# Transformer block with adaptive layer norm: row maxima in three single PSUM banks, four banks for exponentials, new job orders

### What is the reference?

```python
def reference(L0_attn_x, L0_attn_WQ, L0_attn_WK, L0_attn_WV, L0_attn_WO, L0_ffn_W1, L0_ffn_b1, L0_ffn_W2, L0_ffn_b2, L0_c, L0_wmod):
...
        scores = jnp.einsum('bhqd,bhkd->bhqk', Q, K) / jnp.sqrt(jnp.float32(dk))
        causal = jnp.tril(jnp.ones((S, S), dtype=bool))
        scores = jnp.where(causal, scores, NEG)
        m = jnp.max(scores, axis=-1, keepdims=True)
        e = jnp.exp(scores - m)
        attn = e / jnp.sum(e, axis=-1, keepdims=True)
        out = jnp.einsum('bhqk,bhkd->bhqd', attn, V)
        out = jnp.swapaxes(out, -3, -2).reshape(*x.shape[:-1], -1)
        return out @ WO.T
...
        h1 = jnp.einsum('gmh,goh->gmo', xg, W1) + b1[:, None, :]
        h2 = jnp.einsum('gmo,gho->gmh', h1, W2) + b2[:, None, :]
...
    x = L0_attn_x
    mod = (_silu(L0_c) @ L0_wmod).reshape(L0_c.shape[0], 6, 1, -1)
    sa, ca, ga, sb, cb, gb = (mod[:, 0], mod[:, 1], mod[:, 2], mod[:, 3], mod[:, 4], mod[:, 5])
    ga = (2 * (ga >= 0) - 1) * jnp.maximum(jnp.abs(ga), 0.25)
    gb = (2 * (gb >= 0) - 1) * jnp.maximum(jnp.abs(gb), 0.25)
    h = _layernorm(x, axis=-1) * (1 + ca) + sa
    x = x + ga * _L0_attn_ref(h, L0_attn_WQ, L0_attn_WK, L0_attn_WV, L0_attn_WO)
    h = _layernorm(x, axis=-1) * (1 + cb) + sb
    x = x + gb * _L0_ffn_ref(h, L0_ffn_W1, L0_ffn_b1, L0_ffn_W2, L0_ffn_b2)
    return x
```

### What was edited?

An M job now fills one bank with the scores of one head of a pair (or two heads of the same x side by side, where the width is at most 256), so that there are 320 units in place of 160. The banks for maxima are three single ones and those for exponentials and projections four. VectorE reduces one head at a time also off the diagonal, where it took both heads of a pair in one instruction. After the last M job the jobs that VectorE reads have two banks, since the third then holds products with the values. All five order strings are new: that of TensorE has 160 more M jobs and no N jobs, and that of VectorE 160 more R jobs. The last half's sums are added to the residual in two instructions in place of one. The matmuls that nobody reads stay 16 in the first units, and those at the end write another bank.

```diff
 O_RING = 3
 Q_RING = 8
 K_RING = 8
-M_RING = 2
-E_RING = 3
+M_RING = 3
+E_RING = 4
 TERMS = 48
 UNIT_AT = 62
 EXP_K = 64
...
     units = []
     for t in range(HALF // P):
         if c:
-            units += [(p, t, 0, HALF, (e,), False) for e in range(2)]
+            units += [(p, t, 0, HALF, (e,), False, x) for e in range(2) for x in range(2)]
         width = P * (t + 1)
-        units += [(p, t, c, width, e, True) for e in (((0, 1),) if width <= HALF // 2 else ((0,), (1,)))]
+        units += [(p, t, c, width, e, True, x) for e in (((0, 1),) if width <= HALF // 2 else ((0,), (1,))) for x in range(2)]
     return units
 
 
...
 PE_ORDER = """
-GvMMvaaNvMMMNvNrmMEEMEEENqqEMNqqEENVrMEEqqEMMGMEvvMEENVEENVrENEEVNEvNEvqqNENEVEEEMVEEMaEMVVrEMEE
-NEPMNPENEMEVNEEPMEENPNVENEEVEENVraMENVVENEEEMEVEEMVEENqqNEEVEEMENqqNEEVENMEEVEEMEMEVEEENNavvNEEV
...
+GvMMMvMaMMvMMMMaMMvMMMMrmMEMMMEEEMqMMqMMqqMMEEEMrVMEMEEMqMMqMEMEGMMEMvvEMEMMEVMErVEMEMVEMEEMEMvv
+MMqEMMqMMVEMEMMEVMEEMMEaEMMEEVrVMMPMMMPMEMEMEVMEMEEMPMMMEPMMVEMMEEEVMMaMVrMMEEMEEVVMEEMMEqqMEEMV
+MMEEEMVEMqqMEMMVMMaMEEMVEMEMEMVMEEMMEEEMVMEEMMEEMvMMvMMrVMMEEEqMMaqMMMVEMEEMVMEVEMMvMMMvEMMEVEMM
...
 
     count, jobs = {}, []
     for job in order.replace("\n", ""):
-        name = "M" if job == "N" else job
-        item, piece = divmod(count.get(name, 0), PIECES.get(name, 1))
-        count[name] = count.get(name, 0) + 1
-        jobs.append((job, item + FIRST_ITEM.get(name, 0), piece))
+        item, piece = divmod(count.get(job, 0), PIECES.get(job, 1))
+        count[job] = count.get(job, 0) + 1
+        jobs.append((job, item + FIRST_ITEM.get(job, 0), piece))
     return jobs
 
 
 PE_JOBS = jobs_in(PE_ORDER)
 ACT_USES = [(job, item) for job, item, piece in PE_JOBS if job in TO_ACT and piece == 0]
-DVE_USES = [("M" if job == "N" else job, item) for job, item, piece in PE_JOBS if job in TO_DVE + "N" and piece == 0]
+DVE_USES = [(job, item) for job, item, piece in PE_JOBS if job in TO_DVE and piece == 0]
 ACT_SLOT = {use: i for i, use in enumerate(ACT_USES)}
 DVE_SLOT = {use: i for i, use in enumerate(DVE_USES)}
 SIDE_ACT = [use for use in ACT_USES if use[0] != "E"]
 SIDE_DVE = [use for use in DVE_USES if use[0] != "M"]
+LAST_MAX = max(i for i, use in enumerate(DVE_USES) if use[0] == "M")
+DVE_BANK = [i % M_RING if i <= LAST_MAX else (i - LAST_MAX - 1) % (M_RING - 1) for i in range(len(DVE_USES))]
+
+
+def reads_before(slot, bank):
+
+    return max((i for i in range(slot) if DVE_BANK[i] == bank), default=-1) + 1
 
 
 def read_by_act(job, item):
...
 EARLY_CHUNKS = 4
 FIRST_PASSES = 4
 FIRST_LOADED = 16 * 8
-FILLED_UNITS = range(2, 10)
+FILLED_UNITS = range(4, 20)
 
 
 def low_count(i):
...
                 return wmod_norm[:, dh, D * which + oh:D * which + D:DH]
             return rest_cols(which, dh, P * oh, P)
 
-        ps_max = ps("ps_max", [P, 2 * M_RING, HALF])
+        ps_max = ps("ps_max", [P, M_RING, HALF])
         ps_exp = ps("ps_exp", [P, E_RING, HALF])
         ps_out = ps("ps_out", [P, HALF])
 
...
             return ps_exp[:, ACT_SLOT[job, item] % E_RING, :]
 
         def dve_bank(job, item):
-            return ps_max[:, 2 * (DVE_SLOT[job, item] % M_RING), :]
+            return ps_max[:, DVE_BANK[DVE_SLOT[job, item]], :]
 
         def aT_bank(i):
             return ps_max[:, i, :] if i < 2 else act_bank("a", i)
 
-        def dve_banks(job, item):
-            first = 2 * (DVE_SLOT[job, item] % M_RING)
-            return ps_max[:, first:first + 2, :]
-
         def qk_bank(i):
-            return ps_exp[:, i, :] if i < 3 else ps_out[:, :] if i < EARLY_CHUNKS else act_bank("q", i)
+            return ps_exp[:, i, :] if i < EARLY_CHUNKS else act_bank("q", i)
 
         def v_bank(i):
             return act_bank("v", i)
 
         def mod_bank(norm):
-            return ps_max[:, 3, :] if norm == 0 else dve_bank("m", 1)
+            return ps_max[:, 2, :] if norm == 0 else dve_bank("m", 1)
 
         def gate_bank(b):
             return act_bank("G", b)
...
 
         def last_out_bank(i):
 
-            return (ps_max[:, 3, :], ps_out[:, :])[i]
+            return (ps_max[:, M_RING - 1, :], ps_out[:, :])[i]
 
         LAST = 2 * B - 1
+
+        def last_sums(i):
+
+            return dve_bank("w", i)[:, 0:D], last_out_bank(i % 2)[:, 0:D]
 
         def residual(half):
 
...
             sem(n) for n in ("cexp_done", "silu_step", "rep_done", "mod_ps", "mod_ev"))
         gate_step, gated = (sem(n) for n in ("gate_step", "gated"))
 
-        smax_ps = [sem(f"smax_ps{x}") for x in range(2)]
+        smax_ps = sem("smax_ps")
         sexp_ps = [sem(f"sexp_ps{x}") for x in range(2)]
         act_filled, dve_filled, act_read, dve_read = (
             sem(n) for n in ("act_filled", "dve_filled", "act_read", "dve_read"))
...
                 else:
                     pe.wait_ge(early_low, s + 1)
 
-            def take_dve_banks(job, item):
+            def take_dve_bank(job, item):
                 s = DVE_SLOT[job, item]
                 if s >= M_RING:
-                    pe.wait_ge(dve_read, s - M_RING + 1)
-                elif s == 0:
-                    pe.wait_ge(aT_ev, 2)
+                    pe.wait_ge(dve_read, reads_before(s, DVE_BANK[s]))
+                elif s < 2:
+                    pe.wait_ge(aT_ev, s + 1)
                 else:
                     pe.wait_ge(mod_ev, 1)
+
+            def take_last_bank():
+
+                pe.wait_ge(dve_read, reads_before(len(DVE_USES), M_RING - 1))
 
             def rows_of(x, rows):
                 return slice(64 * x, 64 * x + rows)
 
-            def scores_for_max(i, tiles):
-                p, t, half, width, evens, diagonal = MAX_UNITS[i]
+            def scores_for_max(i):
+                p, t, half, width, evens, diagonal, x = MAX_UNITS[i]
                 b, c, g = pass_at(p)
                 if i == 0 or MAX_UNITS[i - 1][0] != p:
                     if p < FIRST_PASSES:
...
                             pe.wait_ge(keys_loaded[4 * b + g // 2], 32)
                         if c:
                             pe.wait_ge(keys_loaded[4 * b + 2 + g // 2], 32)
-                take_dve_banks("M", i)
-                first = 2 * (DVE_SLOT["M", i] % M_RING)
+                take_dve_bank("M", i)
+                rows = rows_of(x, UNIT_AT)
                 for e in evens:
                     at = width * e if len(evens) > 1 else 0
-                    for x in tiles:
-                        rows = rows_of(x, UNIT_AT)
-                        last = nc.tensor.matmul(ps_max[:, first + x, at:at + width],
-                                                q_stack[rows, p % Q_RING, e, P * t:P * t + P],
-                                                k_stack[rows, 4 * b + g, e, HALF * half:HALF * half + width],
-                                                start=True, stop=True)
-                        if e == evens[-1]:
-                            last.then_inc(smax_ps[x], 1)
+                    last = nc.tensor.matmul(dve_bank("M", i)[:, at:at + width],
+                                            q_stack[rows, p % Q_RING, e, P * t:P * t + P],
+                                            k_stack[rows, 4 * b + g, e, HALF * half:HALF * half + width],
+                                            start=True, stop=True)
+                last.then_inc(smax_ps, 1)
 
             def scores_for_exp(i):
                 n, x, evens, width = EXP_SLOTS[i]
...
                     pe.wait_ge(act_read, read_by_act("v", 4 * b + 2 * c + 1))
                     if p > 0:
                         pe.wait_ge(o_copied, p)
-                    else:
-                        pe.wait_ge(early_low, EARLY_CHUNKS)
                     if p == PASSES - 1:
-
-                        pe.wait_ge(dve_read, read_by_dve("M", len(MAX_UNITS) - 1))
+                        take_last_bank()
 
                 parts = [(ps_out[:, :], 0, HALF, steps_of(p))] if p < PASSES - 1 else [
                     (last_out_bank(i), HALF // 2 * i, HALF // 2 * (i + 1), STEPS_OF_TOKENS[i]) for i in range(2)]
...
 
                 if dh == 0:
                     pe.wait_ge(divided, 2 * LAST + 1)
-                    take_dve_banks("w", i)
+                    take_dve_bank("w", i)
                     pe.wait_ge(gated, 5 * (LAST // 2) + 2)
                 else:
                     pe.wait_ge(dve_read, read_by_dve("z", i % 2))
                     pe.wait_ge(dve_read, read_by_dve("z", 2 + i % 2))
                 for t in range(2):
                     at = P * (2 * (i % 2) + t)
-                    last = nc.tensor.matmul(dve_banks("w", i)[:, t, 0:D], o_num[:, LAST % 2, dh, at:at + P],
+                    last = nc.tensor.matmul(last_sums(i)[t], o_num[:, LAST % 2, dh, at:at + P],
                                             wo_gated[:, dh, :], start=(dh == 0), stop=(dh == DH - 1))
                 if dh == DH - 1:
                     last.then_inc(dve_filled, 1)
...
 
             values_begun = False
             for job, item, piece in PE_JOBS:
```

(95 more changed lines are left out.)

### What did one profiled run look like?

One profiled execution on the slowest core, in us unless ns is written; L12 is line 12 of the kernel. 1 busy time (PEld: TensorE's weight loads), 2 busy tenths in 40 slices (PEclk: granted clock), 3 DMA queues, 4 the chain that ended last, 5 costly groups with the idle time before them and its releaser, 6 DMA issues.

```text
span 288.7 us, 6452 instructions; the slowest of 8 cores (283.4 to 288.7 us)
## 1 busy us (share of the span) xinstructions
PE 281.2 (97%) x2117; PEld 124.7 (43%) x2118; DVE 245.1 (85%) x752; ACT 201.6 (70%) x419; POOL 127.7 (44%) x209
## 2 busy tenths in 40 slices
PE   8999999999999999999999999999999999999995
PEld 2656535445543244324333243352324323554674
DVE  5868999999899999888999999989898997056692
ACT  2233276786389978698879899988788788698321
POOL 5113336496291573144225648441250347617740
PEclk9998999899899999899999999999999999999999
DMA  6925173675622136325315712445211030103104
GB/s 134 320 86 163 56 229 108 165 206 159 174 63 74 39 89 180 104 90 147 95 56 116 224 53 76 130 100 134 72 42 57 5 126 0 40 21 94 36 3 145
DMA packets 29461, 30.41 MB, mean 105 GB/s; under 512 B 7028, under 2 KB 24436, under 8 KB 29428
## 3 DMA queue, kind: packets, MB, share of 16 engines
q1 hardware_dynamic: 28468, 29.26, 35.9%
q10 hardware_dynamic: 960, 0.74, 0.8%
HBM read 17.55 MB, written 10.60 MB: 98 GB/s over the span
## 4 chain that ended last, share of the span: by engine, by line
PE 88%; DVE 6%; ACT 3%; issue 2%; ACTq 0%; DVEq 0%
PE ps_out L710 23%; PE ps_exp L679 16%; PE ps_max L660 11%; PE ps_max L766 10%; PE ps_exp L757 6%; PE ps_out L916 4%; DVE scratch L1167 3%; PE ps_exp L786 3%; ACT probs L1000 3%; PE ps_exp L902 3%; PE ps_exp L721 2%; PE ps_exp L744 2%; PE ps_max L799 1%; PE ps_exp L891 1%; PE ps_max L825 1%
## 5 line engine op out<-in xcount | busy, mean ns | idle before, releaser
L1000 ACT ACTIVATE probs<-ps_exp 128x512 f32<-128x512 f32 (+2 forms) x320 | 156.7, 561 | 24.2 <-PE ps_exp L679 22.6
L1167 DVE CUSTOM_DVE_ANT_0 scratch<-ps_max,causal 128x128 bf16<-128x128 f32 (+3 forms) x256 | 110.1, 485 | 4.5 <-PE ps_max L660 3.6
L1174 DVE TENSOR_REDUCE mx_low<-ps_max 128x2 f32<-128x1024 f32 x64 | 76.5, 1218 | 5.3 <-PE ps_max L660 4.4
L710 PE MATMUL ps_out<-probs,v_ones 128*32 128x512 f32 (+3 forms) x768 | 78.8, 491 | 0.2
L679 PE MATMUL ps_exp<-q_stack,k_stack 64*128 64x512 f16 (+3 forms) x384 | 77.0, 331 | 0.9 <-ACT probs L1000 0.3
L660 PE MATMUL ps_max<-k_stack,q_stack 62*128 62x512 f16 (+3 forms) x384 | 67.5, 333 | 1.2 <-DVE mx L1167 0.8
L1418 POOL TENSOR_SCALAR_AFFINE_SELECT probs<-probs 128x512 f32<-128x512 f32 x64 | 40.3, 635 | 52.0 <-ACT probs L1000 51.9
L679 PEld LDWEIGHTS ps_exp<-q_stack,k_stack 64*128 64x128 f16 x384 | 25.1, 94 | 60.2 <-ACT probs L1000 45.9
L660 PEld LDWEIGHTS ps_max<-k_stack,q_stack 62*128 62x128 f16 x384 | 19.5, 95 | 31.2 <-issue 14.8
L710 PEld LDWEIGHTS ps_out<-probs,v_ones 128*32 128x32 f32 x768 | 17.0, 109 | 24.9 <-issue 17.9
L1441 POOL TENSOR_TENSOR rstd<-rstd,exponent 128x4 f32<-128x4 f32 (+1 forms) x9 | 8.9, 985 | 28.3 <-DVE rstd L1210 28.3
(11 more groups left out here) (123 smaller groups left out, 307.9 us busy)
## 6 DMA issues: line engine op xcount, KB each, us to landing
qk_parts<-stage SPq DMA_DIRECT2D x36, 128.0 KB, 2.4
outputs<-o_raw SPq DMA_DIRECT2D x14, 256.0 KB, 2.2
xa<-in_x SPq DMA_DIRECT2D x6, 512.0 KB, 7.0
q_stack<-qk_parts SPq DMA_DIRECT2D x12, 192.0 KB, 3.5
k_stack<-qk_parts SPq DMA_DIRECT2D x12, 192.0 KB, 3.7
w<-in_w SPq DMA_DIRECT2D x2, 1024.0 KB, 8.1
o_num<-outputs SPq DMA_DIRECT2D x14, 128.0 KB
o_rden<-reciprocals SPq DMA_DIRECT2D x14, 128.0 KB
```

The source lines that it names most:

```text
L710: last = nc.tensor.matmul(bank[32 * h:32 * h + 32, first:end], v_ones[:, b, j, at:at + 32], probs[:, n % RING, h, first - HALF + width:end ...
L1000: nc.scalar.activation(probs[:, n % RING, at:4:2, 0:width] if heads > 1 else probs[:, n % RING, at, 0:width], act_bank("E", i)[:, 0:heads ...
L1167: ins = nc.vector.tensor_tensor_reduce(scratch[:, first // 2, x, at:at + width], ps_max[:, first + x, at:at + width], causal[:, HALF - wid ...
L1174: nc.vector.tensor_reduce(mx_low[:, p % 2, :, evens[0], t], ps_max[:, first:first + 2, 0:width], AX_X, ALU.max).then_inc(dve_read, 1)
```

### What were the times without the change?

| | us |
|---|---|
| time, median of 2 runs | 291.78 (291.28 to 292.29) |
| profiled execution, its own time | 290.38 |
| span of its slowest core | 288.7 |
| spans of the cores | 283.4 to 288.7 |
| TensorE busy | 281.2 (97%) |
| VectorE busy | 245.1 (85%) |
| ScalarE busy | 201.6 (70%) |
| GpSimd busy | 127.7 (44%) |
| mean granted TensorE clock of the cores | 0.977 to 0.999 |

### What was expected?

TensorE, VectorE and ScalarE were taken to share the middle of the kernel. 291.8 + 3 (added VectorE work) - 2.5 (coupling removed) = 292.3 us, range 286.0 to 299.0.

### What happened to the run time?

Slower: a run takes 5.8% more time than it did.

The changed kernel takes 308.27 us (median of 11 runs, 306.48 to 312.46), the kernel before beside it 291.18 us (10 runs, 290.65 to 292.29). The ratio is 1.0576, 95% interval 1.0534 to 1.0617: slower by 5.8%, some 17 us. In some executions the chip shows a slower state with a lower granted clock, as in the one at 312.46 us; ratios are of the others. The profiled execution took 306.79 us; its cores span 299.7 to 305.1 us, and their mean granted clocks are 0.969 to 0.979.

A forecast was written before the change was run, and what follows sets the result against it.

The forecast's parts named there:

- Three banks for four, each freed after one head instead of two: Banks for maxima: freeing each after one head, with further-ahead exponentials, removes coupling; 2.5 us back together, by judgement.
- the other side: Matmuls of two heads on TensorE wait for separate banks and may overlap less often; no size of its own.
- The waits for VectorE: TensorE's visible waiting for VectorE's maxima is only 0.8 us, though a short wait can hide under a matmul's tail.
- Splitting the reductions: On VectorE, 64 reductions of 1024 elements become 128 of 512: 10.4 us more, 3 us of it at the end.
- The fourth bank for exponentials: Lets TensorE run further ahead of ScalarE, busy 154.69 of 200 us; counted within the 2.5 us back.
- The new orders: Only in the faster case: freer orders remove 3% hidden stalls from 20 to 250 us, 285 us; over 2% faster 0.20.
- The slower side: VectorE becomes the limit and all 10 us show: 302 us, called less likely; slower by over 2% 0.20.

### Why was the prediction wrong?

The prediction was 292.3 us with a range of 286 to 299; the kernel took 308.27 us, ratio 1.0576.

**The main cause is the bank that the maxima lost; its price is shown under the old job orders, and for the changed kernel it is inferred.** With the job orders of the kernel before and single-head units (each job for maxima fills one bank, with one head), four banks for maxima and three for exponentials gave a ratio of 0.999 to the kernel before; taking away one bank for maxima and nothing else gave 1.108. In that pair of runs TensorE's visible waits for VectorE rose from 0.2 to 16.1 us, and 28.5 of the 30.4 us lie at the matmuls for maxima, as idle time before them and as lost overlap between the two heads of a pair. With the freed bank given to the exponentials it was 1.102, so that under these orders the bank paid back next to nothing. With the new orders on top, which is the changed kernel, the ratio is 1.058.

Taken in the other order, the steps put the blame elsewhere. The new orders on the old split (four banks for maxima, three for exponentials) gave 1.139, and exchanging the bank then gains eight points. So banks and orders do not add up: the old orders hang on the fourth bank for maxima, the new ones on the fourth for exponentials, and there are not enough banks for both. What the runs do show is that single-head units cost nothing, that three banks for maxima were slow under both sets of orders (1.102 and 1.058), and that the new orders did not win the bank's price back.

Point by point:

1. *Three banks for four, each freed after one head instead of two, were counted as a gain: 2.5 us back.* This is the step that failed. Freeing a bank after one head is worth nothing here (0.999 with four single banks), and the loss of a bank costs 10.8% under the old orders. The prediction took three for four in passing and gave it no price.

2. *It named the other side, that the matmuls of two heads may overlap less often, and set it inside those 2.5 us.* The 192 matmuls for maxima of 512 columns cover 59.6 us in the changed kernel against 43.7 before. Since other matmuls fill some of that time, this is no direct loss; where only the bank was taken away, the matmuls for maxima cover 11.1 us more.

3. *The waits for VectorE were read as small, 0.8 us, from the matmuls' rows.* The row was right, but it shows that four banks were enough, not that one could be spared. The weight loads of the same kernel stood 11.6 us for VectorE, and 45.2 us in the changed one. That VectorE was busy 39.18 of the 40 us from 140 to 180 us and TensorE 39.58 was seen too; that two engines so full need the stock between them is argued.

4. *Splitting the reductions was priced at 10.4 us on VectorE, 3 of them at the end.* The size was nearly right: 681 ns for one, so 2 x 681 - 1218 = 144 ns a pair and 9.2 us in all. At the end it costs nothing: split reductions with the old banks and orders measured 0.999.

5. *The fourth bank for exponentials was expected to let TensorE run ahead.* Under the old orders it changes 1.108 to 1.102, within the intervals. Under the new orders it is needed, since with three of them and four for maxima the ratio is 1.139; so it is worth something only in orders laid out for it.

6. *The new orders were given no sum of their own.* They take four points of a hundred off on three and four banks (1.102 to 1.058, measured on different chips) and add fourteen on four and three (0.999 to 1.139).

7. *The slower side was VectorE as the limit, 302 us.* Both number and mechanism missed. With its reductions off the diagonal halved, VectorE had 31 us less to do and the changed kernel stayed at 1.063. VectorE's total work does not set the time.

**What stays open.** What the 5.8% consist of in the changed kernel is settled only in part. Some 10 of the 16.4 us are lost by pass 8 and no run takes them apart. Another 6 us arise where the exponentials of pass 14 wait 5.9 us for their negated maxima, whose transfer stood behind 1280 KB of others in the queue; TensorE ran at its lower clock level from 246 to 252 us behind it. With those maxima moved ahead in the queue this stall went, but 2.2 us of idle time and the lower clock came back from 250 to 260 us and the ratio was 1.065, so the stall has no price yet. The length of the reductions off the diagonal is not the remainder. Nor was it tried whether other orders would do better with three banks, or the changed kernel with three banks for maxima and three for exponentials.

### What carries over to other kernels?

Where two engines are both over 90% busy and hand data through a ring, price the loss of a slot by itself, and do not read short waits as a sign that a slot is spare: the waits can be short because the slot is there, as here, where the loss of one took them from 0.2 to 16.1 us. Ask also how many slots the order fills in one go; pairs fit four banks, and not three. When a change moves both buffer counts and a static order, run the four combinations before giving either the blame, since an order made for one split of the buffers can be bad under another (1.102 and 1.139 here, against 0.999 and 1.058). For waits of a pipelined TensorE look at its weight loads too, whose rows are not covered by tails. And when an edit is meant to remove a stall, look at the stages behind it for the idle time that it may have moved there.

### What did the runs show of the hardware?

- A reduction over 512 PSUM columns takes 679 to 681 ns on VectorE and one over 2 x 512 takes 1218 ns, so that two for one cost 144 ns more, less than the masked maxima's rows had led to expect (162 ns).
- Between the issue of a 4 KB transfer and the matmul that waits for it lay 8.5 us when it stood behind 1280 KB in one queue (237.84 to 246.33 us), and 3.1 us when those came after it (236.87 to 240.0 us).
- After TensorE had stood for 5.9 us the granted clock was at its lower level, 1.2 GHz, from 246 to 252 us, and a group of eight products of 384 columns took 1.51 us in place of 0.85. With the stall moved, the same came after it: eight products of 512 columns took 1.99 us in place of 1.06. That is a cost of a stall beyond its own length.
- Two matmuls on different rows of TensorE, issued back to back, overlap: 384 of them with a mean of 327 ns covered 69.8 us. With one bank fewer to write to, and 17.7 us of idle time before them, they covered 80.9 us.
